# DLRM tower with a two-layer CIN: all look-ups in one burst, placements and spreads inside D, and half of tile 1's spreads on VectorE

### What does this kernel compute?

```python
def _cin_layer(x_prev, x0, W, b):                       # 26 fields, K = 32, H = 128
    return jnp.einsum('bik,bjk,hij->bhk', x_prev, x0, W) + b[None, :, None]

e = jnp.stack([tbl_f[ids[:, f]] for f in range(26)], axis=1)      # (2048, 26, 32)
x1 = _cin_layer(e, e, W1, b1)
x2 = _cin_layer(x1, e, W2, b2)
z = jnp.sum(jnp.concatenate([x1, x2], axis=1), axis=-1)           # (2048, 256)
h = jnp.concatenate([z, dense_ctx], axis=1)
h = jnp.maximum(h @ W_top1 + b_top1, 0.0)
h = jnp.maximum(h @ W_top2 + b_top2, 0.0)
y = h @ W_top3
```

### What does the change do?

All seven look-ups follow D[13] instead of one behind each of D[13] to D[19], and the selections follow D[14] instead of D[21]. ScalarE spreads tile 0's low fields behind D[13] (instead of D[20]), copies all four look-up banks there with three placements behind each of the first three, and does the rest of the placements for A and those for B between the following products. The high fields of tile 0's first half are spread in quarters behind D[20] to D[23] instead of behind D[25]. The placements for z are spread over D[3] to D[11]. The spread of tile 0's second half is cut in two, with the third quad's copies between. For tile 1, VectorE spreads the low fields of both halves, and ScalarE the high fields alone.

```diff
-        LOOK_UP_FROM = 13
-        SELECT_AT = LOOK_UP_FROM + NO + 1
-        PLACE_A_FROM, PER_PRODUCT = 13, 2
-        SPREAD_AT = 20
-        Z_EARLY, Z_NEXT = 8, 14
+        LOOK_UP_AT = {13: range(0, NO)}
+        LOOKED_AT = [max(x for x, tables in LOOK_UP_AT.items() if tables.start <= n) for n in (1, 3, 5, NO - 1)]
+        SELECT_AT = max(LOOK_UP_AT) + 1
+        PLACE_A_FROM, PER_PRODUCT, A_PER_BANK, PER_B = 13, 2, 3, 2
+        SPREAD_FROM = 20
+        Z_FIRST, Z_AT = 11, {3: 14, 6: 16, 9: 19, 11: 22}
...
+            def spread_low(hf):
+                dve.wait_ge(moments, QH * (1 + hf))
+                for q4 in range(Q):
+                    last = nc.vector.tensor_copy(*spread(1, 0, hf, q4))
+                last.then_inc(spread_v, 1)
+
             turn_part(1, 0)
             prepare(1, 0, 0, QT)
+            spread_low(0)
             turn_part(1, 1)
+            spread_low(1)
             keep_z2(0)
...
-                if 0 <= x - LOOK_UP_FROM < NO:
-                    look_up(x - LOOK_UP_FROM)
+                for n in LOOK_UP_AT.get(x, ()):
+                    look_up(n)
...
                         pe.wait_ge(spread_done, 2 * i + hf + 1)
+                        if i > 0:
+                            pe.wait_ge(spread_v, hf + 1)
...
+            def spread_quarter(i, part, hf, q4):
+                act.wait_ge(transposed, 2 * i + part + 1)
+                last = nc.scalar.activation(*spread(i, part, hf, q4), ACT.Copy)
+                if part == 1 and q4 == Q - 1:
+                    last.then_inc(spread_done, 1)
...
+            place(places_z, 0, Z_FIRST, z_staged, [len(places_z)])
+            z_placed, a_placed, b_placed = Z_FIRST, 0, 0
...
-                if x - 1 in LOOKED_AT:
-                    k = LOOKED_AT.index(x - 1)
...
-                if x >= PLACE_A_FROM:
-                    n = (x - PLACE_A_FROM) * PER_PRODUCT
-                    place(places_a, n, n + PER_PRODUCT, placed, [OWN_A, PA])
-                if x == SPREAD_AT:
+                if x == min(LOOK_UP_AT):
                     act.wait_ge(m_zero, 2)
                     spread_part(0, 0, 0)
+                if x == PLACE_A_FROM:
+                    wait_kept(act, FH)
+                for k in range(len(psL)):
+                    if x == LOOKED_AT[k]:
+                        act.wait_ge(looked_up, k + 1)
+                        n = slice(2 * k * B, min(2 * k + 2, NO) * B)
+                        nc.scalar.activation(found[:, n], psL[k][0:3 * K, 0:n.stop - n.start], ACT.Copy).then_inc(l_kept, 1)
+                        if x == PLACE_A_FROM and k < len(psL) - 1:
+                            place(places_a, a_placed, a_placed + A_PER_BANK, placed, [OWN_A, PA])
+                            a_placed += A_PER_BANK
+                if x > PLACE_A_FROM:
+                    place(places_a, a_placed, a_placed + PER_PRODUCT, placed, [OWN_A, PA])
+                    a_placed += PER_PRODUCT
+                    if a_placed > len(places_a):
+                        ready = sum(s <= x for s in READS_B)
+                        n = min(ready, b_placed + PER_B)
+                        wait_kept(act, x + 1)
+                        place(places_b, b_placed, n, placed, [len(places_b)])
+                        b_placed = n
+                if 0 <= x - SPREAD_FROM < Q:
+                    spread_quarter(0, 1, 0, x - SPREAD_FROM)
...
             wait_kept(act, F)
-            spread_part(0, 1, 0)
-            place(places_b, 0, len(places_b), placed, [len(places_b)])
-            place(places_z, Z_EARLY, Z_NEXT, z_staged, [len(places_z)])
+            place(places_b, b_placed, len(places_b), placed, [len(places_b)])
             keep_moments([0, 1])
-            spread_both(0, 1)
-            keep_moments(range(2, QT))
+            spread_both(0, 1, range(2))
+            keep_moments([2])
+            spread_both(0, 1, range(2, Q))
+            keep_moments(range(3, QT))
...
-            spread_part(1, 0, 0)
+            spread_part(1, 1, 0)
             keep_z1(0)
-            spread_part(1, 1, 0)
             keep_h1(0)
-            spread_part(1, 0, 1)
+            spread_part(1, 1, 1)
             keep_moments([QT])
-            spread_part(1, 1, 1)
             keep_moments([QT + 1])
```

More of the change, by code:

```diff
@@ L208, in build_dlrm_tower @@
         KEPT_BY_DVE = (10, 12)
-        LOOK_UP_FROM = 13
-        SELECT_AT = LOOK_UP_FROM + NO + 1
-        LOOKED_AT = [LOOK_UP_FROM + min(n, NO - 1) for n in range(1, NO + 1, 2)]
-        PLACE_A_FROM, PER_PRODUCT = 13, 2
-        SPREAD_AT = 20
-        Z_EARLY, Z_NEXT = 8, 14
+        LOOK_UP_AT = {13: range(0, NO)}
[4 more added lines that the diff above has]
+        Z_FIRST, Z_AT = 11, {3: 14, 6: 16, 9: 19, 11: 22}
         RUN, RUN_LAST, LAST = 4, 4, 20
@@ L234, in build_dlrm_tower @@
         transposed, spread_done, prepared = sem("transposed"), sem("spread_done"), sem("prepared")
+        spread_v = sem("spread_v")
         x_moments, moments, x_kept, kept = sem("x_moments"), sem("moments"), sem("x_kept"), sem("kept")
@@ L410, in build_dlrm_tower @@
         b_a = [(1, q, False, 0, FH - 1, stX, ROW_X, 0) for q in range(FH)]
-        places_a, places_b = [], []
+        places_a, places_b, READS_B = [], [], []
         for todo, own in ((places_a, own_a), (places_b, own_b)):
-            for rule in own:
+            for rule in sorted(own, key=lambda rule: block(rule[0], rule[1])[2] if own is own_b else 0):
                 out, t1, _, _, _, _, with_q, pairs, less, s = places(*rule)
@@ L421, in build_dlrm_tower @@
                     todo.append((out(s, s, *pairs), t1(s, s, *pairs)))
+                    if own is own_b:
+                        READS_B.append(s)
             if own is own_a:
@@ L425, in build_dlrm_tower @@
         places_b.append((stY[:, :, ROW_G + CONST], D[:, FH:F, BIAS1]))
+        READS_B.append(F - 1)
         places_z = [(stZ[:, 0, ROW_G + CONST:ROW_G + CONST + 1], b12[:, 0:1])]
@@ L437, in build_dlrm_tower @@
             places_z.append((stZ[:, u, r:r + rows], w1s[:, AB + n:AB + n + rows]))
-        assert Z_NEXT <= len(places_z) and len(places_a) <= PER_PRODUCT * (F - PLACE_A_FROM)
+        assert max(Z_AT.values()) <= len(places_z) and len(places_a) <= PER_PRODUCT * (F - PLACE_A_FROM)
         PA, PALL = len(places_a), len(places_a) + len(places_b)
@@ L742, in _ @@
                                  start=True, stop=True).then_inc(d_done, 1)
-                if x == LOOK_UP_FROM:
+                if x == min(LOOK_UP_AT):
                     pe.wait_ge(ids_cast, 1)
@@ L922, in place, with spread_both @@
                         last.then_inc(signal, 1)
-            def spread_both(i, hf):
+            def spread_both(i, hf, quarters):
                 act.wait_ge(m_zero, 4)
                 act.wait_ge(transposed, 2 * i + 2)
-                for q4 in range(Q):
+                for q4 in quarters:
                     s = slice(K * q4, K * q4 + K)
@@ L931, in spread_both @@
                                                 embT[s, i, :, hf * HG:hf * HG + HG], ACT.Copy)
-                last.then_inc(spread_done, 1)
+                if quarters.stop == Q:
+                    last.then_inc(spread_done, 1)
[3 more added lines that the diff above has]
+                if part == 1 and q4 == Q - 1:
+                    last.then_inc(spread_done, 1)
             def spread_part(i, part, hf):
-                act.wait_ge(transposed, 2 * i + part + 1)
                 if i > 0:
@@ L940, in spread_part @@
                 for q4 in range(Q):
-                    last = nc.scalar.activation(*spread(i, part, hf, q4), ACT.Copy)
-                if part == 1:
-                    last.then_inc(spread_done, 1)
+                    spread_quarter(i, part, hf, q4)
             act.wait_ge(ones_set, 1)
@@ L955, in _ @@
                     nc.scalar.activation(D[:, x, :], psT[x % 4][:, 0:W1N], ACT.Copy).then_inc(d_kept, 1)
-                if x == REST_ROUND_AT - 2:
-                    place(places_z, 0, Z_EARLY, z_staged, [len(places_z)])
+                if x in Z_AT:
+                    place(places_z, z_placed, Z_AT[x], z_staged, [len(places_z)])
+                    z_placed = Z_AT[x]
                 if x == REST_ROUND_AT:
@@ L960, in _ @@
                     round_table(1, rest32)
-                if x - 1 in LOOKED_AT:
-                    k = LOOKED_AT.index(x - 1)
-                    act.wait_ge(looked_up, k + 1)
-                    n = slice(2 * k * B, min(2 * k + 2, NO) * B)
-                    nc.scalar.activation(found[:, n], psL[k][0:3 * K, 0:n.stop - n.start], ACT.Copy).then_inc(l_kept, 1)
+                if x == min(LOOK_UP_AT):
+                    act.wait_ge(m_zero, 2)
+                    spread_part(0, 0, 0)
                 if x == PLACE_A_FROM:
                     wait_kept(act, FH)
-                if x >= PLACE_A_FROM:
-                    n = (x - PLACE_A_FROM) * PER_PRODUCT
-                    place(places_a, n, n + PER_PRODUCT, placed, [OWN_A, PA])
```

(13 more changed lines are left out.)

### Where does the old version spend its time?

One profiled execution on the slowest core, in us unless ns is written; L12 is line 12 of the kernel. 1 busy time (PEld: TensorE's weight loads), 2 busy tenths in 40 slices (PEclk: granted clock), 3 DMA queues, 4 the chain that ended last, 5 costly groups with the idle time before them and its releaser, 6 DMA issues.

```text
span 116.0 us, 2037 instructions; the slowest of 8 cores (110.5 to 116.0 us)
## 1 busy us (share of the span) xinstructions
PE 97.3 (84%) x663; PEld 78.7 (68%) x663; DVE 70.4 (61%) x330; ACT 75.1 (65%) x214; POOL 49.1 (42%) x46
## 2 busy tenths in 40 slices
PE   6919988899999449609992799999997799999992
PEld 1205424477756149519991799999997699998990
DVE  2299499999406979999989995106991034100121
ACT  7900998314969999999619628577999996200022
POOL 0688888889865702982847838200000000000000
PEclk9999999999999999975699557999999999999999
DMA  2998660000010181000010220000000000020000
GB/s 30 189 263 222 206 223 11 11 11 6 11 16 13 20 327 71 6 6 20 9 13 6 30 47 0 11 6 0 0 6 6 0 0 0 4 44 17 0 0 0
DMA packets 3174, 5.40 MB, mean 47 GB/s; under 512 B 966, under 2 KB 2379, under 8 KB 3036
## 3 DMA queue, kind: packets, MB, share of 16 engines
q1 hardware_dynamic: 1948, 4.65, 14.0%
q0 software_dynamic: 1216, 0.63, 4.3%
HBM read 5.10 MB, written 0.17 MB: 45 GB/s over the span
## 4 chain that ended last, share of the span: by engine, by line
PE 43%; ACT 33%; issue 9%; DVE 8%; DMA 4%; SPq 1%; ACTq 0%
PE psZ L816 11%; ACT M L941 10%; PE psT L789 8%; PE psT L796 7%; DVE wz L536 4%; PE psT L741 4%; PE psH L771 4%; ACT M L930 3%; ACT staging L947 3%; DMA over<-TYX 3%; ACT D L955 2%; ACT TYX L996 2%; ACT staging L920 2%; DVE P L548 2%; DVE parts L554 2%
## 5 line engine op out<-in xcount | busy, mean ns | idle before, releaser
L477 POOL DMA_INDIRECT emb<-in_tbl,head x38 | 45.5, 1198 | 23.8 <-DMA emb<-in_tbl,head 12.5
L589 DVE TENSOR_TENSOR P<-embT 128x32 f32<-128x32 f32 (+25 forms) x130 | 25.6, 319 | 0.8 <-issue 0.8
L741 PE MATMUL psT<-w1s,TYX 128*128 128x428 f32 x52 | 22.9, 575 | 3.1 <-DMA TYX<-in_weights 2.3
L789 PE MATMUL psT<-M,P 128*96 128x96 f32 x128 | 15.0, 264 | 8.2 <-ACT M L930 3.8
L789 PEld LDWEIGHTS psT<-M,P 128*96 128x96 f32 x128 | 13.4, 178 | 9.4 <-issue 7.9
L816 PE MATMUL psZ<-TYX,wz 111*128 111x128 f32 (+3 forms) x144 | 18.8, 291 | 0.0
L816 PEld LDWEIGHTS psZ<-TYX,wz 111*128 111x128 f32 (+3 forms) x144 | 18.2, 207 | 0.1
L741 PEld LDWEIGHTS psT<-w1s,TYX 128*128 128x128 f32 x52 | 9.8, 209 | 11.5 <-issue 7.7
L796 PE MATMUL psT<-M,P 128*111 128x100 f32 x128 | 16.6, 276 | 0.0
L955 ACT ACTIVATE D<-psT 128x428 f32<-128x428 f32 x24 | 11.5, 528 | 6.7 <-PE psT L741 5.2
L796 PEld LDWEIGHTS psT<-M,P 128*111 128x111 f32 x128 | 15.2, 194 | 0.1
(11 more groups left out here) (94 smaller groups left out, 125.3 us busy)
## 6 DMA issues: line engine op xcount, KB each, us to landing
tower<-in_tower SPq DMA_DIRECT2D x1, 1088.0 KB, 5.2
P<-in_hot SPq DMA_DIRECT2D x1, 896.0 KB
TYX<-in_weights SPq DMA_DIRECT2D x1, 704.0 KB
emb<-in_tbl,head POOLq DMA_INDIRECT x38
TYX<-in_weights SPq DMA_DIRECT2D x1, 512.0 KB
TYX<-in_weights SPq DMA_DIRECT2D x1, 448.0 KB
TYX<-in_weights SPq DMA_DIRECT2D x1, 338.0 KB, 4.4
over<-TYX SPq DMA_DIRECT2D x2, 84.5 KB
```

The costliest lines, as they stand in the source:

```text
L477: pool.indirect_dma_start(out=emb[:, i, pos(f), :], out_offset=None, in_=t[f"tbl_{f}"], in_offset=bass.IndirectOffsetOnAxis(ap=idx[:, i, f ...
L589: last = nc.vector.tensor_tensor(pairs[:, :, r:r + w].rearrange("p r n -> p n r"), embT[:, i, lo:hi + 1, g], embT[:, i, s:s + 1, g].to_bro ...
L741: nc.tensor.matmul(psT[x % 4][:, 0:W1N], w2t[:, x, :], w1s[:, :], start=True, stop=True).then_inc(d_done, 1)
L789: last = nc.tensor.matmul(psT[2 + k % 2][0:X_ROWS, g * Q * XC:(g + 1) * Q * XC], P[:, hf, r, ROW_X:ROWS], M[:, hf, r, :, 0:XC], start=True ...
```

### How long did it take before?

| what | value |
|---|---|
| time, median of 3 runs | 116.97 us (116.12 to 117.67) |
| the profiled execution | 117.76 us, span 116.0 us on core 7 |
| spans of the eight cores | 110.5 to 116.0 us |
| busy: TensorE | 97.3 us (84%) |
| busy: ScalarE | 75.1 us (65%) |
| busy: VectorE | 70.4 us (61%) |
| busy: GpSimd | 49.1 us (42%) |
| chain that ended last, by engine | PE 43%, ACT 33%, issue 9%, DVE 8%, DMA 4% |
| mean granted TensorE clock, core 7 | 0.941 |

### What was predicted before the run?

ScalarE's order bounds the profiled core to about 44 us, later tile 1's last gathers at 74.75 us; tile 1's moments end near 93.5 instead of 98.8 us, 17 us remain: 5.4 off 116.97, or 111.6 us, range 109.2 to 114.3.

### Did it help?

Run time went up by 3.2%.

| what | before | changed |
|---|---|---|
| time, median | 117.32 us | 120.38 us |
| ratio, 95% interval | | 1.032 (1.018 to 1.047) |
| spans of the eight cores in the profiled execution | 110.5 to 116.0 us | 109.4 to 118.5 us |
| busy: TensorE / ScalarE / VectorE / GpSimd | 97.3 / 75.1 / 70.4 / 49.1 us | 98.5 / 72.3 / 73.2 / 51.2 us |

The medians are over all four runs of each kernel, while the ratio and the spans in the next paragraph are over the runs in the faster of the two states that such a program has (for the kernel before, the spans take in its later runs too). The interval leaves out 1, so the change is slower, but it is not shown to be slower by more than 2%.

The account below looks back on a forecast made before the run.

Parts of the forecast that it names:

- D's end stays near 39 us: End of D: stays near 39 us, as ScalarE then has about 10 us of work against TensorE's 9.
- The first copies start some 4 us earlier: ScalarE behind D: its first copies of the moments start some 4 us earlier.
- the restart moves to 48.5 us: TensorE's restart at 51.9 us, behind a 3.76 us gap, moves only to about 48.5 us.
- Tile 0's z2: End of tile 0's z2: 5 to 6 us earlier, not all of which is kept.
- Nothing in the change hastens the gathers: Tile 1's last gathers: they land at 74.75 us, and nothing in the change hastens them.
- The path behind the last gathers: Transpose 0.4, VectorE's four copies about 1.6, z2's copy 0.35, first pair products 1.7; tile 1's moments start near 79 us.
- The way that was named for the other side: TensorE idles 3 to 4 us before late gathers, returns at half clock; gives back 3 to 4 us: 115.2 us, chance 0.12.
- ScalarE's two shed spreads: Tile 1's moments: ScalarE sheds two spreads of about 2.4 us each, closing TensorE's 1.3 us gap behind the second quad.

### Why was the prediction wrong?

**The main cause.** The kernel was forecast 5.4 us faster and is 3.2% slower. The loss is the burst of look-ups, all seven behind one of D's products: with one look-up behind each of seven products again, ScalarE's copies and nine placements beside them spread out accordingly, and everything else of the change kept, the kernel takes 114.76 us, ratio 0.980 (0.971 to 0.989) to the kernel before, where the whole change has 1.032. In the changed kernel's profile it costs through GpSimd's gathers: the gather of tile 1's last table is late on two of the eight cores, up to 80.34 us for the transpose that waits for it (75.20 us without the burst, 76.41 before), and every core ends 37.6 to 39.4 us behind that transpose, so the latest of eight sets the time. That the other runs are slow by the same way is not shown, as one execution of each kernel has a trace.

**"D's end stays near 39 us": failed.** The first step of the sum gave ScalarE about 10 us of work in D behind the look-ups. Its last copy of D ended at 43.02 us on the slowest core, and the load issued right behind it went out at 41.7 to 43.0 us over the eight cores, against about 39.6 to 40.0 before. On that core ScalarE was through with the look-ups only at 30.87 us and needed 12.15 us from there, 1.24 of them waiting, where 39 us with 10 us of work asks for a start at 29. A product with a quarter of a spread took ScalarE 1.37 us (0.53 copy, 0.21 placement, 0.58 spread, and the steps between), one with two placements about 0.75; copies back to back had taken 0.44 us each in the kernel before (five in 2.21). Moving work from behind D into D left it on the same engine's path. With the look-ups apart D ended at the same time (the load at 41.3 to 43.3 us), so it is ScalarE's queue, not the burst, that sets D's end; and since that kernel is fast, the later D is not the loss.

**"The first copies start some 4 us earlier" and "the restart moves to 48.5 us": failed, as a result.** The first moments started at 41.7 to 43.1 us in the changed kernel, 42.1 to 42.5 before. The second half restarted at 53.1 to 55.1 us, against 51.9 to 54.1: the third quad's copies, 1.5 us of ScalarE, now lie ahead of its spread's end. TensorE still came back at half clock there (granted clock 0.50 from 54.4 to 60 us on the slowest core), eight passes in 1.57 us for 0.84 at full clock. Tile 0's z2 was to end 5 to 6 us earlier; its last products on TensorE ended at 77.2 us on the slowest core, against 79.3 before.

**"Nothing in the change hastens the gathers": true, but the sum also needed that nothing delays them, and that failed.** The sum held the last gathers' landing fixed at 74.75 us, one core's value in one execution. It varied between cores from 69.9 to 76.4 us (start of the transpose) before, and nothing was said on what could delay it. In the changed kernel the seventeenth gather took 4.2 to 4.3 us on five of eight cores and 1.05 on three. Those five issued the last gather of their next run of four at 41.1 to 42.6 us, 0.3 to 0.6 us ahead of the 1.09 MB tower load, and waited 4.8 to 6.3 us for it. On the other three the wait was about 1.6 us. The kernel before has the same collision on three cores, with waits of 5.1 to 7.2 us. With the tower load issued at 25 us, no run waited above 2.2 us behind the first and the last transpose was at most at 75.94 us, with the 4.3 us gathers still there: that the long wait is the load's is shown. What it costs is not: on three of the five cores that waited, the transpose was at 74.35 to 75.21 us, no later than without the wait, and only the two that waited longest had it near 80. The kernel with the early load took 117.62 us, 115.19 at best, against 115.95 before, which is unclear; its slowest core in the profile was late without any such wait, with D's end at 48.2 us behind waits in the look-ups. In that execution the loss is not the gathers', and how much of the whole loss is the collision's stays open.

**The path behind the last gathers: one term left out.** The moments of tile 1 were placed 4.3 us behind the last gathers' transpose. They came 6.7 us behind it on the slowest core (80.34 to 87.08). VectorE keeps z2 and ScalarE z1 of tile 0 only behind that transpose and the spreads, and tile 0's first tower layer, left out of the sum, then stands between: TensorE idles 4.60 us for z1 and runs the layer at half clock (granted 0.50) from 83.51 to 87.08 us. The way that was named for the other side (TensorE idle ahead of late gathers, back at half clock, z2's copy late) is what happened there, at 3.6 us instead of under 2 at full clock; it was priced on gathers at 74.75 us, though, and missed that these could be 5 us later. The transpose 5.6 us later and the moments 2.4 us further behind it are 8.0 of the 8.8 us between the forecast and the result.

**What held.** ScalarE's two shed spreads closed the gap of TensorE behind tile 1's second quad: from the start of tile 1's moments to their end it took 14.6 us on the slowest core instead of 16.1; the sum had 14.5. With D's part alone, without this one, the ratio was 1.056 (1.042 to 1.071); its interval overlaps that of the whole change, so what this part is worth in the end is not shown.

**What stays open.** Why a burst of look-ups on TensorE lengthens a gather on GpSimd. The gather at 27.99 us lasts to 32.30, and VectorE's train of pair products lies from 25.98 to 31.60 us; but the train is at about the same place in the kernel before, where the same gather mostly took 1.0 us. A seventeenth gather of 4.2 us or more was seen on 14 of 32 cores with both the burst and ScalarE's early spread beside it, on one of 8 with either one taken out, and on none of 16 with neither. Where the seventeenth passed in 1.0 to 1.6 us, the eighteenth could be the long one, at 2.1 to 3.0 us. Either of the two took over 2 us on 20 of 32 cores with both, on 4 of 8 with the burst alone, on 2 of 8 with the early spread alone, and on 5 of 16 with neither. So the change makes a long gather more frequent and does not bring it in. No run tells how it does.

### What carries over to other kernels?

On a chip whose slowest core is the time, read the event that every core waits for on all cores before moving work: before the change that event lay near 70 us on five cores and at 75 to 76 us on three, and the median core tells nothing of those. A step that moves D's end by 2 to 3 us also moves the load that is issued behind it, and a small awaited gather that goes out just ahead of a 1 MB load can land with the load, as here; place such a load by what it meets, not by when it is allowed. And work that is moved within one engine's queue gains only what that engine was idle for: sum its real row durations, not the back-to-back ones.

### What did the runs show of the hardware?

- A gather on GpSimd (an indirect DMA) beside a train of VectorE's products of two SBUF operands either took its usual time or was held until the train was over. Over the eight traces 346 gathers began within a train of 13 such products: 239 took under 1.3 us, and 70 took 2 us or more, of which 62 ended 0.68 to 0.72 us behind the train (31.60 and 32.30 us on core 6 of the changed kernel). No gather of 2 us or more was seen without such products beside it. The memset of 128x864 that GpSimd ran within the same train took 0.84 us, as outside it. The Trainium skill, "SBUF — State Buffer", section "Who interferes with whom", states that a VectorE instruction with two SBUF inputs contends with a GpSimd instruction that reads SBUF, not with one that only writes it. The long gathers, which read their indices there, and the memset agree with that; the 239 short gathers show that a train beside a gather is not enough. That it is the cause was not tried.
- A run of four gathers of 128 rows each, last issued at 42.59 us, landed only about when a 1.09 MB load issued at 43.04 us did, after 6.33 us of waiting; without the load beside it a run last issued at 42.12 us was awaited for 1.63 us.
